# Attention values as LN(x) times VO beside the query product, the first net input one slot later, wout's low half on GpSimd, mask steps on VectorE

### What does this kernel compute?

```python
# x: (8, 256, 128) float32
x = x + attn(LN(x), Q, K, VO)      # softmax attention, rank 64
x = x + ffn(LN(x), W_in, b_in, W_out)
x = x + mix(LN(x), W_write, W_read, decay, log_alpha)
x = x + ffn(LN(x), W_in, b_in, W_out)

def attn(x, Q, K, VO):
    xq = jnp.einsum('btd,rd->btr', x, Q)
    xk = jnp.einsum('bue,re->bur', x, K)
    scores = jnp.einsum('btr,bur->btu', xq, xk) / sqrt(dim)
    a = jax.nn.softmax(scores, axis=2)
    return jnp.einsum('btu,bue->bte', a, x @ VO)

def ffn(x, W_in, b_in, W_out):     # 8 trees of 255 nodes, depth 7
    logits = x @ W_in.T + b_in
    decisions = logits > 0
    # from each root, the decisions choose a path of 8 nodes
    # dmap is 1 on the nodes of the paths, 0 elsewhere
    return (silu(logits) * dmap) @ W_out.T

def mix(x, W_write, W_read, decay, log_alpha):
    # gated causal read: token t reads tokens s < t,
    # weighted by gamma ** (t - 1 - s), gamma = sigmoid(decay)
    return x + exp(log_alpha) * (reads @ W_read.T)
```

### What was edited?

The values LN(x) times VO are formed in the slot of the query product (`a_values`), copied to SBUF (`vt`), and multiplied by the turned exps directly (`a_output`); `a_gather` and its copy are gone. The slots go from 7 to 5, and what followed them is written out behind the loop: the first net's input (`a_high(0)`, `a_low(0)`) stands ahead of the last group's exps and maxima. The low half of `wout` moves from VectorE to GpSimd in four parts. The eight mask steps move from GpSimd, two instructions each, to VectorE, one instruction each, all in unit 0. The inputs of the net's groups 1 to 3 are made one or two units later, and three more warm-up products stand in slot 0.

```diff
-A_STEPS = 7
+A_STEPS = 5
...
             a_norm(GROUPS)
             pool.wait_ge(ln1b_ready, TILES)
-            for n in range(MASK_FIRST):
-                mask_step(n)
+            pool.wait_ge(wout_high, 1)
+            for part in range(4):
+                nodes = slice(4 * part, 4 * part + 4)
+                nc.gpsimd.tensor_tensor(wout_lo[:, nodes, :], raw[:, 1, 512 * part:512 * part + 512].rearrange(
+                    "p (t n) -> p t n", n=D), wout_hi[:, nodes, :].bitcast(F32), ALU.subtract).then_inc(wout_low, 1)
             a_norm(GROUPS + 1)
             a_shift_of(1)
-            mask_step(MASK_FIRST)
 
...
-
-                    a_norm(GROUPS + 2 + n // 2)
-                    a_shift_of(2 + n // 2)
+                if n in (2, 4):
+
+                    a_norm(GROUPS + 1 + n // 2)
+                    a_shift_of(1 + n // 2)
                 if q == 0 and mixes(i - 1):
...
                     low(i, 2 * q + 1)
-                step = {0: 4, 2: 5, 4: 6, 5: 7}.get(n)
-                if step:
-                    mask_step(step)
-                if step == BITS - 1:
-                    pool.wait_ge(mask_steps, BITS)
-                    nc.gpsimd.tensor_copy(mask[:, T:MW], mask[:, 0:MW - T]).then_inc(mask_ready, 1)
...
-            def a_gathered(g):
-
-                act.wait_ge(z_done, g + 1)
-                nc.scalar.copy(yz[:, g, :], ps[g * BPG][:]).then_inc(z_ready, 1)
+            def a_values(g):
+
+                act.wait_ge(v_done, g + 1)
+                nc.scalar.copy(vt[:, g, :, :].rearrange("p n d -> p (n d)"), ps[g * BPG][:]).then_inc(v_ready, 1)
...
                     nc.scalar.copy(wout_hi[:].rearrange("p t n -> p (t n)"), raw[:, 1, :]).then_inc(wout_high, 1)
                 g = slot - 2
                 if 0 <= g < GROUPS:
-                    a_exp(g, 0)
-                    if g == GROUPS - 1:
-
-                        a_high(0)
-                    a_exp(g, 1)
+                    for b in range(BPG):
+                        a_exp(g, b)
                 g = slot - 1
                 if 0 <= g < GROUPS:
 
                     act.wait_ge(y_done, g + 1)
                     nc.scalar.copy(yz[:, g, :], ps[g * BPG + 1][:]).then_inc(y_ready, 1)
+                    a_values(g)
                 g = slot
...
-                if slot == A_STEPS - 1:
-                    nc.scalar.activation(touch[:], edec[:, 0:1], ACT.Silu)
 
             for slot in range(A_STEPS):
                 a_slot(slot)
+            a_copy(2)
+            a_high(0)
+            for b in range(BPG):
+                a_exp(GROUPS - 1, b)
+            nc.scalar.activation(touch[:], edec[:, 0:1], ACT.Silu)
 
             act.wait_ge(columns_in, 16)
-            act.wait_ge(w_low, 2)
+            act.wait_ge(w_low, 1)
...
             def silu_inner(i, q):
                 n, t = UNITS * i + q, 2 * q
+                if n == 1:
+
+                    act.wait_ge(wout_low, 4)
...
                 high(i, 2 * q + 1, leaf_acts, n + 1)
                 if n == 0:
-                    a_gathered(GROUPS - 1)
+                    a_copy(GROUPS - 1)
...
                     normalise(1, ln2, xn, ln2_ready, i - 1)
-                if n in (0, 2, 4):
+                if n in (1, 3, 5):
                     a_normalise(1 + n // 2)
-                if n in (1, 3, 5):
-                    a_high(1 + n // 2)
+                if n in (2, 4, 6):
+                    a_high(n // 2)
...
+            def a_max(g):
+                for b in range(BPG):
+                    n = g * BPG + b
+
+                    dve.wait_ge(sc_done, n + 1)
+                    nc.vector.reduce_max(mx[:, g, b * UT:(b + 1) * UT],
+                                         ps[n][:].rearrange("p (u t) -> p u t", u=UT), AX_X).then_inc(mx_done, 1)
+                    dve.wait_ge(mx_done, n + 1)
+                    nc.vector.tensor_scalar(nmx[:, g, b * UT:(b + 1) * UT], mx[:, g, b * UT:(b + 1) * UT],
+                                            -SCALE, None, ALU.mult).then_inc(nmx_ready, 1)
...
+            def a_inverse(g):
+
+                dve.wait_ge(exp_ready, (g + 1) * BPG)
+                nc.vector.reciprocal(rinv[:, g, :], esum[:, g, :]).then_inc(rinv_ready, 1)
+
+            def mask_step(n):
+
+                dve.wait_ge(gam, n + 2)
+                if n:
+                    dve.wait_ge(mask_steps, n)
+                nc.vector.scalar_tensor_tensor(out=mask[:, 0:T], in0=bits[:, n, :], scalar=gpow[:, n:n + 1],
+                                               in1=mask[:, 0:T] if n else bits[:, BITS, :], op0=ALU.max,
+                                               op1=ALU.mult).then_inc(mask_steps, 1)
...
             def a_slot(slot):
-                if slot == 5:
+                if slot == 4:
                     a_residual(0)
                     a_stats_of_residual(0)
...
-                if slot == 5:
+                    a_max(g)
+                if slot == 4:
 
                     a_normalise(GROUPS, 0, ln1b_ready)
-                if slot == 6:
-                    a_residual(1)
-                    a_low(0)
-                    a_stats_of_residual(1)
...
-                if slot in (3, 4):
-
-                    hi, lo = ((win_hi, win_lo), (wout_hi, wout_lo))[slot - 3]
-                    dve.wait_ge((w_high, wout_high)[slot - 3], 1)
-                    nc.vector.tensor_tensor(lo[:].rearrange("p t n -> p (t n)"), raw[:, slot - 3, :],
-                                            hi[:].rearrange("p t n -> p (t n)").bitcast(F32),
+                    a_inverse(g)
+                if slot == 3:
+
+                    dve.wait_ge(w_high, 1)
+                    nc.vector.tensor_tensor(win_lo[:].rearrange("p t n -> p (t n)"), raw[:, 0, :],
+                                            win_hi[:].rearrange("p t n -> p (t n)").bitcast(F32),
                                             ALU.subtract).then_inc(w_low, 1)
...
+            a_residual(1)
+            a_inverse(2)
+            a_low(0)
+            a_stats_of_residual(1)
+            a_max(GROUPS - 1)
+            dve.wait_ge(bits_in, 16)
...
                 wait(dve, low_ready, STEPS * i + t - ABUF + 1)
+                if n == 1:
+
+                    dve.wait_ge(wout_low, 4)
...
             def unit(i, q):
                 n = UNITS * i + q
                 decide(i, q)
+                if n == 0:
+                    for step in range(BITS // 2):
+                        mask_step(step)
                 right_side(i, q)
                 left_side(i, q)
                 leaves(i, q)
+                if n == 0:
+                    for step in range(BITS // 2, BITS):
+                        mask_step(step)
+                    a_inverse(GROUPS - 1)
+                    dve.wait_ge(mask_steps, BITS)
+                    nc.vector.tensor_copy(mask[:, T:MW], mask[:, 0:MW - T]).then_inc(mask_ready, 1)
...
-                if n in (2, 4, 6):
-                    a_low(n // 2)
+                if n in (3, 6, 7):
...
+            def a_values(g):
+
+                pe.wait_ge(lnd_ready, g + 1)
+                for j in range(TILES):
+                    last = nc.tensor.matmul(ps[g * BPG][:, j * D:(j + 1) * D], lnd[:, g, j * P:(j + 1) * P], vo_sb,
+                                            start=True, stop=True)
+                last.then_inc(v_done, 1)
+
             def a_output(g):
 
-                pe.wait_ge(z_ready, g + 1)
+                pe.wait_ge(et_ready, (g + 1) * BPG)
                 for j in range(TILES):
-                    last = nc.tensor.matmul(ps[g * BPG + 1][:, j * D:(j + 1) * D], yz[:, g, j * P:(j + 1) * P],
-                                            vo_sb, start=True, stop=True)
+                    b, u = divmod(j, UT)
+                    for v in range(UT):
+                        last = nc.tensor.matmul(ps[g * BPG + 1][:, j * D:(j + 1) * D],
+                                                ee[:, g, b, v, u * P:(u + 1) * P], vt[:, g, b * UT + v, :],
+                                                start=v == 0, stop=v == UT - 1)
                 last.then_inc(o_done, 1)
 
-            def a_gather(g):
-
-                pe.wait_ge(et_ready, (g + 1) * BPG)
+            def a_scores(g):
+
+                pe.wait_ge(y_ready, g + 1)
+                pe.wait_ge(v_ready, g + 1)
                 for b in range(BPG):
-                    for v in range(UT):
-                        last = nc.tensor.matmul(ps[g * BPG][:, b * T:(b + 1) * T], lnt[:, g, b * UT + v, :],
-                                                ee[:, g, b, v, :], start=v == 0, stop=v == UT - 1)
-                last.then_inc(z_done, 1)
+                    for u in range(UT):
+                        at = b * T + u * P
+                        last = nc.tensor.matmul(ps[g * BPG + b][:, u * T:(u + 1) * T], yz[:, g, at:at + P],
+                                                lnd[:, g, b * T:(b + 1) * T], start=True, stop=True)
+                    last.then_inc(sc_done, 1)
...
```

(101 more changed lines are left out.)

### What did one profiled run look like?

One profiled execution on the slowest core, in us unless ns is written; L12 is line 12 of the kernel. 1 busy time (PEld: TensorE's weight loads), 2 busy tenths in 40 slices (PEclk: granted clock), 3 DMA queues, 4 the chain that ended last, 5 costly groups with the idle time before them and its releaser, 6 DMA issues.

```text
span 260.5 us, 3536 instructions
## 1 busy us (share of the span) xinstructions
PE 252.7 (97%) x1176; PEld 194.6 (75%) x1176; DVE 174.6 (67%) x381; ACT 193.7 (74%) x291; POOL 193.2 (74%) x158
## 2 busy tenths in 40 slices
PE   8799989999999999999999999999999999999994
PEld 2478967777776778878877777778877777777772
DVE  3987978787597438855697529856677547556663
ACT  2289559997889657889478957888576968776871
POOL 2450196999999984989499985989479777885980
PEclk9799999999999999999999999999999999999999
DMA  6900000000000000000000000000010001000101
GB/s 198 412 27 3 1 0 0 3 1 0 0 1 3 0 0 3 0 1 0 3 0 1 0 3 0 0 0 3 0 40 0 4 0 42 0 3 0 40 0 40
DMA packets 5201, 5.40 MB, mean 21 GB/s; under 512 B 384, under 2 KB 4672, under 8 KB 4928
## 3 DMA queue, kind: packets, MB, share of 16 engines
q1 hardware_dynamic: 4672, 4.78, 5.4%
q10 hardware_dynamic: 512, 0.40, 0.5%
HBM read 4.14 MB, written 1.05 MB: 20 GB/s over the span
## 4 chain that ended last, share of the span: by engine, by line
PE 76%; POOL 13%; ACT 4%; issue 2%; DMA 2%; DVE 1%; DVEq 0%; SPq 0%
PE ps L893 28%; POOL al L338 9%; PE ps L858 9%; PE ps L859 9%; PE ps L860 9%; PE ps L889 4%; PE ps L766 3%; PE ps L817 3%; PE ps L789 2%; DMA xs<-in_x 2%; PE ps L823 1%; PE ps L956 1%; PE ps L945 1%; PE ps L937 1%; PE ps L798 1%
## 5 line engine op out<-in xcount | busy, mean ns | idle before, releaser
L338 POOL TENSOR_TENSOR al<-act_buf,ah 128x1024 fp32r<-128x1024 f32 x63 | 149.8, 2402 | 34.9 <-ACT ah L488 34.6
L488 ACT CAST ah<-act_buf 128x1024 fp32r<-128x1024 f32 x63 | 66.3, 1052 | 2.0
L474 ACT ACTIVATE act_buf<-ps,col_sb 128x512 f32<-128x512 f32 x64 | 43.6, 686 | 29.8 <-PE ps L889 16.1
L858 PE MATMUL ps<-xh,win_lo 128*128 128x512 f32 x128 | 57.1, 446 | 1.1 <-DVE xl L573 1.1
L893 PE MATMUL ps<-ah,wout_lo 128*128 128x512 f32 x128 | 52.7, 411 | 0.0
L859 PE MATMUL ps<-xl,win_hi 128*128 128x512 f32 x128 | 50.8, 396 | 0.0
L860 PE MATMUL ps<-xh,win_hi 128*128 128x512 f32 x128 | 50.7, 396 | 0.0
L893 PE MATMUL ps<-ah,wout_hi 128*128 128x512 f32 x128 | 50.5, 395 | 0.0
L662 DVE TENSOR_SCALAR side<-ps,col_sb 128x512 bf16<-128x512 f32 x32 | 24.0, 751 | 36.7 <-PE ps L889 36.7
L679 DVE SCALAR_TENSOR_TENSOR act_buf<-ps,col_sb,side 128x512 f32<-128x512 f32 x64 | 45.1, 747 | 1.1
L654 DVE TENSOR_SCALAR dec<-ps,col_sb 128x512 bf16<-128x512 f32 x32 | 23.9, 747 | 32.3 <-PE ps L860 32.3
(11 more groups left out here) (109 smaller groups left out, 297.4 us busy)
## 6 DMA issues: line engine op xcount, KB each, us to landing
xs<-in_x SPq DMA_DIRECT2D x4, 256.0 KB, 5.0
act_buf<-in_w_in SPq DMA_DIRECT2D x1, 1024.0 KB, 7.8
act_buf<-in_w_out SPq DMA_DIRECT2D x1, 1024.0 KB, 9.7
out_tokens<-xs SPq DMA_DIRECT2D x3, 256.0 KB, 2.3
bits<-in_bits_c SPq DMA_DIRECT2D x1, 576.0 KB, 10.8
sq_sb<-in_squares ACTq DMA_DIRECT2D x1, 256.0 KB, 4.9
out_tokens<-xs SPq DMA_DIRECT2D x2, 128.0 KB, 1.9
qk_sb<-in_q_k ACTq DMA_DIRECT2D x1, 64.0 KB, 3.5
```

What stands on the lines that cost most here:

```text
L338: nc.gpsimd.tensor_tensor(al[:, a, :, :], act_buf[:, a, :, :], ah[:, a, :, :].bitcast(F32), ALU.subtract).then_inc(low_ready, 1)
L474: nc.scalar.activation(act_buf[:, t % ABUF, j, :], ps[j][:], ACT.Silu, bias=bias[:, 4 * q + j:4 * q + j + 1]).then_inc(inner_acts, 1)
L488: nc.scalar.copy(ah[:, a, :, :], act_buf[:, a, :, :]).then_inc(high_ready, 1)
L858: nc.tensor.matmul(bank, lo, rhi, start=start, stop=False)
```

### How fast was the old version?

| | |
|---|---|
| time, median of 3 runs | 262.39 us (262.11 to 262.67) |
| the profiled execution's own time | 262.33 us |
| its span | 260.5 us |
| TensorE products (PE) | 252.7 us, 97% of the span |
| TensorE weight loads (PEld) | 194.6 us, 75% |
| ScalarE (ACT) | 193.7 us, 74% |
| GpSimd (POOL) | 193.2 us, 74% |
| VectorE (DVE) | 174.6 us, 67% |
| chain that ended last, by engine | PE 76%, POOL 13%, ACT 4% |
| granted TensorE clock, mean | 0.993 of full |

### What happened to the run time?

The edit cost 4.0% of the run time.

The changed kernel takes 273.19 us (median of 6 runs, 271.57 to 273.95) against 262.49 us in the same comparison: ratio 1.040, 95% interval 1.0373 to 1.0426. It is 10.7 us slower. The profiled execution took 271.57 us, the shortest of the six; its span is 269.8 us against 260.5.

The account below looks back on a forecast made before the run. TensorE was taken to bound the kernel, busy 252.7 of 260.5 us. Gains of 1.7 us (earlier logits, after givebacks) and 0.7 us (GpSimd) summed to 2.4 us off: 260.0 us, range 258.0 to 261.8.

Parts of the forecast that it names:

- about 1.7 us: Gain forecast to remain from the earlier first logits after unit 0's givebacks and unit 1's larger output product.
- early start of the logits of 3.5 us: Ahead of the first net: first logits at about 31.5 us instead of 34.97, some 3.5 us earlier.
- a larger output product: In unit 1, output(3) on TensorE was forecast to take about 0.9 us more.
- 2 to 2.5 us less 0.9 us: Table load and first SiLU pair 2 to 2.5 us earlier, less about 0.9 us more for output(3) in unit 1.
- a pile-up in unit 0: Opposite case: maxima, exps and mask steps delay decision and first SiLU beyond the gain; 263.5 us; slower had chance 0.07.
- Earlier first logits: Before the first net, a serial trip (exp, turn, gather, copy, product) goes; logits some 3.5 us earlier.
- The wait for `xl`: Ahead of the first logits, TensorE's 1.06 us wait for xl was counted as lost time to win.
- the slow stretch that the forecast counted as won: Near 9 us, query product at 1.97 us against 1.02 later; won if three extra warm-up products hold the clock.
- What unit 0 gives back: Unit 0: last group's maxima, exps and four mask steps leave table load and first SiLU only 2 to 2.5 us earlier.
- GpSimd's relief: From 42 to 82 us, four mask steps (5.2 us) leave GpSimd's chain; worth about 0.7 us.

### Why was the prediction wrong?

The forecast was 260.0 us, faster; measured were 273.19 us, 10.7 us slower than before.

**Main cause.** The mask steps on VectorE met GpSimd's low halves. Each step reads the bits and the running mask, both from SBUF. Four stand behind unit 0's leaves, VectorE's last work for that unit, where GpSimd begins the first low halves; there two of them took 2.59 and 2.39 us instead of 0.48, each ending 0.3 us after the GpSimd instruction that was running, and the four 6.23 us together. Unit 1's decision started at 48.28 us instead of 42.22, TensorE stood idle for 7.02 us, and its granted clock fell to the lower of its two levels, 1.2 of 2.4 GHz (0.50 of full from 49 to 53 us): six products behind the wait cost 0.43 us each in place of 0.23, and from the penalties, the first products that need the decision, to the end of the first output products TensorE took 4.35 us (49.08 to 53.43) where the kernel before took 2.55 us at full clock for the same instructions (49.61 to 52.16), 1.8 us more. Four runs show it. With the steps back on GpSimd the changed kernel took 263.6 us. With the steps alone put into the old kernel it took 270.5 us. With all eight moved ahead of GpSimd's first low half it took 266.6 us, and each step 0.5 us. With the second operand of the four late steps read from PSUM, which leaves their factors out of the mask, they took 2.22 us beside a running low half, and the kernel 269.0 us.

The Trainium skill ("SBUF — State Buffer", section "Who interferes with whom") says that a VectorE instruction with two SBUF inputs contends with a GpSimd instruction that reads SBUF, and that the later of the two is blocked until the first is done. The trace agrees: the step begun at 41.42 us ended at 44.01, 0.30 us after the low half that ran from 41.35 to 43.71; the next ended at 46.49, 0.30 us after the second low half (43.67 to 46.19).

**The step that failed.** The forecast kept "about 1.7 us" of an early start of the logits of 3.5 us. What it took off was, in unit 0, the last group's maxima and exps and four mask steps ahead of the right side, and in unit 1 a larger output product. (Its own terms, 2 to 2.5 us less 0.9 us, leave 1.1 to 1.6 us, not 1.7.) The other four steps, behind the leaves, were in no term, and no step was priced beside a running GpSimd instruction. They cost 6.23 us on VectorE's way to the next decision. The way in which the forecast could miss was named at the right place, a pile-up in unit 0, but as plain work, with 263.5 us; plain work was only 3.0 of the some 9.5 us that the steps cost: with all eight ahead of the right side the kernel took 266.6 us, with none on VectorE 263.6 us.

**Earlier first logits.** Expected at about 31.5 us, measured 32.54: right in direction, 2.43 us of the expected 3.5, and in part by luck. The wait for `xl` shrank from 1.06 to 0.30 us, and did so in all six profiled executions of the new front, the change's and those of the five runs built on it (0.30 to 0.31 us). But the forecast also counted on the three extra warm-up products to hold the clock for the first query product, and they did not always do so. Timeline of PE in two other runs, first the change with GpSimd's first low half made to wait for the mask steps, then the kernel before with the mask steps alone moved to VectorE:

```profile
10.25 1.89 PE L845 MATMUL ps<-lnd,qk 128*128 128x512 f32 x2
...
34.33 0.47 PE L878 MATMUL ps<-xh,win_lo 128*128 128x512 f32 x1 [0.30 <-DVE xl L557]
```

```profile
9.16 1.12 PE L823 MATMUL ps<-lnd,qk 128*128 128x512 f32 x2 [0.68 <-ACT lnd L415]
...
34.99 0.47 PE L858 MATMUL ps<-xh,win_lo 128*128 128x512 f32 x1 [1.06 <-DVE xl L554]
```

In three of the six executions the query product took 1.12 to 1.13 us and the first logits started at 32.32 to 32.54 us; in the other three it took 1.55 to 1.90 us (granted clock 0.80 to 0.91 from 10 to 15 us) and they started at 33.61 to 34.33 us, only 0.6 to 1.4 us earlier than before. In these three TensorE had waited 1.57 to 1.76 us for the first normalised tiles, in the other three 0.32 to 1.07 us; why the tiles came late is not shown. And the slow stretch that the forecast counted as won shows no cost in the old kernel's first logits: in the last two lines the product takes 1.12 us without extra warm-up products, and the first logits still start at 34.99 us, against 34.97 with the slow product.

**What unit 0 gives back.** The table load came 2.0 us earlier (36.36 us), as expected. The first SiLU pair did not: its second half waited 1.08 us for VectorE, where four mask steps stood ahead of the right side, and the high half behind the pair began at 40.23 us, only 0.84 us earlier than before. As expected, the product of the fourth group's exps and values in unit 1 cost 1.95 us, some 0.9 more. But even without the mask steps on VectorE the lead of 34.97 - 32.39 = 2.58 us was down to 1.07 us at unit 1's decision, because the last group's maxima now stand ahead of unit 0's decision and TensorE waits 1.72 us for it (1.11 us with the mask steps on VectorE). The larger product takes the next 0.9 us.

**A new wait.** The later inputs of the other groups were priced at nothing. TensorE waits 1.08 us for the low half of the second group's input (`xl`) at the start of the second round, and with that the lead is lost: 263.6 us with the mask steps back on GpSimd. With these inputs also back at their old units the kernel took 262.9 us, level with the kernel before (ratio 0.9993 to 1.0032).

**GpSimd's relief.** Four mask steps of 1.3 us did leave its loaded stretch and GpSimd did leave the chain, but TensorE was idle for 0.72 us of 70 to 100 us, now in one wait for VectorE's decision, against 0.67 before. The expected 0.7 us did not come. A share of an engine in the chain says who sat on it, not what its relief is worth: TensorE's work fills that stretch in either kernel.

Not every tenth is placed. By the traces, the decision's delay at TensorE (49.08 - 43.42 = 5.66 us), the clock (1.8), the larger product (0.9) and the new wait (1.07) add up to 9.4 us, against 9.3 us between the spans of the two profiled executions. The medians lie 10.7 us apart, as the profiled execution is the fastest of its six; the other 1.4 us are in no trace, and that the late front of some executions makes them up is not shown. With GpSimd's first low half made to wait, or one operand in PSUM, the steps were no longer held but stayed behind the leaves: TensorE then had one wait of 3.0 to 3.5 us and its clock still fell. With the steps moved ahead it had three of at most 2 us and the clock stayed. More than this on the clock is not shown.

### What carries over to other kernels?

Before an elementwise step moves from GpSimd to VectorE, look at where its operands lie and what GpSimd does at that time: here, with two SBUF operands, a step took 0.5 us beside an idle GpSimd, and the rest of the GpSimd instruction and 0.3 us more, 2.6 us in all, beside one that read SBUF. Put it where GpSimd is idle, or give it one operand from PSUM, and keep it out of the queue ahead of a result that TensorE waits for. An early start is worth only what is left of it at the next place where the bounding engine waits. Look at more than one execution before a gain that hangs on the clock is counted.

### What was not expected of the hardware?

- In these traces the hold is shown as busy time of VectorE, not as idle time: the busy share says nothing of it, and what does is the mean of one instruction against its best (1479 ns over the four steps against 476).
- GpSimd may pay a little too: the second low half, begun while a step was held, took 2.52 us, the longest of its 63 (median 2.40), and 2.53 us with the mask steps alone put into the old kernel. Why is not shown.
- Small instructions with one SBUF operand are held as well. With one operand in PSUM for the late steps, the copy of 128x128 elements inside the mask ran beside a low half and took 0.71 us, to 45.47 us where that low half ended at 45.40; after the change it took 0.23 us with GpSimd idle. With the mask steps on GpSimd the scaling of the maxima took 0.72 us beside such a step, 0.17 us otherwise. The reciprocal of the sums, beside the same low half as the copy, kept its 0.17 us. The Trainium skill ("SBUF — State Buffer", section "Who interferes with whom") says that copies and `tensor_scalar` can, when their operands meet certain conditions, take VectorE's second pair of ports and then contend with GpSimd; the 0.71 and 0.72 us agree with that.
- A wait of 7.02 us of TensorE was followed by some 4 us at half clock, which cost 1.8 us, so the wait cost about a quarter more than its length.
